# One score product instead of two: softmax by query rows and PE transposes of the weights, in a two-layer graph network kernel

**Profiler page.** The page is one execution under the profiler, slowest core; times in us unless marked ns, Lnnn a source line. Parts: engine busy times, 40 slices in busy tenths (PEclk is TensorE's granted clock), DMA queues, the critical chain, the costliest instruction groups (busy, mean ns, idle before and its releaser), DMA issues.

```text
span 112.1 us, 2494 instructions; the slowest of 8 cores (110.9 to 112.2 us)
## 1 busy us (share of the span) xinstructions
PE 103.3 (92%) x892; PEld 73.2 (65%) x892; DVE 75.1 (67%) x281; ACT 63.7 (57%) x147; POOL 39.0 (35%) x46
## 2 busy tenths in 40 slices
PE   2999999989999999999999999999999999999900
PEld 1257688468996897568657856976966575656800
DVE  2659379697999997767968331969926471446561
ACT  4112699977795273489433559452228865679070
POOL 7009542597961400428000366600007001152600
PEclk9999999999999999999999999999999999999997
DMA  3699989200000000000000000200000020000023
GB/s 78 194 286 292 230 210 314 84 0 3 6 0 0 6 0 0 0 0 0 9 0 0 0 6 0 94 6 0 0 0 6 0 94 0 6 3 0 0 94 97
DMA packets 6158, 5.93 MB, mean 53 GB/s; under 512 B 513, under 2 KB 6145, under 8 KB 6146
## 3 DMA queue, kind: packets, MB, share of 16 engines
q1 hardware_dynamic: 6146, 5.77, 17.7%
HBM read 4.72 MB, written 1.05 MB: 51 GB/s over the span
## 4 chain that ended last, share of the span: by engine, by line
PE 85%; ACT 9%; issue 2%; DVE 1%; POOL 1%; POOLq 0%; DVEq 0%
PE bank L238 8%; PE bank L144 7%; PE bank L278 7%; PE bank L145 7%; PE bank L146 7%; PE bank L258 6%; PE bank L322 6%; PE bank L266 6%; PE bank L178 5%; PE bank L194 5%; PE bank L154 4%; PE bank L261 3%; PE bank L288 3%; PE bank L332 2%; ACT E L602 2%; PE bank L169 2%
## 5 line engine op out<-in xcount | busy, mean ns | idle before, releaser
L737 POOL TENSOR_TENSOR PA<-PT 128x256 f32<-128x256 f32 x17 | 13.0, 780 | 37.4 <-ACT PT L642 37.3
L478 DVE CUSTOM_DVE_ANT_0 SM<-bank,MN 128x256 f32<-128x256 f32 x64 | 22.7, 418 | 1.8 <-PE bank L238 1.8
L642 ACT ACTIVATE PT<-bank 128x512 f32<-128x512 f32 x32 | 17.0, 598 | 11.6 <-PE bank L266 11.6
L733 POOL TENSOR_TENSOR X<-X,HR 128x512 f32<-128x512 f32 x4 | 5.9, 1484 | 14.0 <-ACT HR L616 14.0
L496 DVE TENSOR_TENSOR PA<-PT 128x256 f32<-128x256 f32 x15 | 6.7, 460 | 4.8 <-ACT PT L642 4.5
L178 PE MATMUL bank<-w0s,HT 128*128 128x258 f32 x32 | 9.2, 437 | 0.1
L238 PE MATMUL bank<-KT,QT 32*128 32x256 f32 x128 | 9.2, 400 | 0.0
L724 POOL TENSOR_SCALAR M<-ADJT 128x512 bf16<-128x512 int32 x3 | 6.0, 2003 | 8.6 <-DMA ADJT<-in_adjt 8.5
L154 PE MATMUL bank<-identb 128*128 128x512 bf16 x19 | 6.9, 510 | 2.1 <-POOL identb L693 2.1
L278 PE MATMUL bank<-PT,V 128*32 128x256 f32 x128 | 8.6, 385 | 0.0
L258 PE MATMUL bank<-M,identb 128*128 128x512 bf16 x32 | 8.2, 380 | 0.2 <-ACT PT L642 0.2
(11 more groups left out here) (119 smaller groups left out, 247.3 us busy)
## 6 DMA issues: line engine op xcount, KB each, us to landing
X<-in_x SPq DMA_DIRECT2D x4, 256.0 KB, 5.9
ADJT<-in_adjt SPq DMA_DIRECT2D x4, 256.0 KB, 8.0
ADJ<-in_adj SPq DMA_DIRECT2D x4, 256.0 KB, 8.4
out_dram<-OUT SPq DMA_DIRECT2D x3, 256.0 KB, 2.6
w0s<-in_w SPq DMA_DIRECT2D x1, 256.0 KB, 5.1
raw<-in_wq SPq DMA_DIRECT2D x1, 256.0 KB, 8.4
raw<-in_wk SPq DMA_DIRECT2D x1, 256.0 KB, 9.1
raw<-in_wv SPq DMA_DIRECT2D x1, 256.0 KB, 10.7
```

The costliest lines, as they stand in the source:

```text
L478: last = dve.tensor_tensor_reduce(out=SM[u][:, t, :], in0=ring["s", u, g][:, t * N:(t + 1) * N], in1=MN[g][:, t, :], scale=-1.0, scalar=BI ...
L642: act.activation(flat(PT[u][:, :, :]), ring["st", u, g][:, :], ACT.Exp, scale=SCALE).then_inc(p_exp, 1)
L737: pool.tensor_tensor(PA[u][:, :], PT[u][:, 0, :], PT[u][:, 1, :], ALU.add).then_inc(p_add[FT * g + u // HG], 1)
```

**Old kernel.**

- median time: 114.4 us
- profiled execution, its own time: 114.13 us
- span of its slowest core: 112.2 us (cores 110.9 to 112.2)
- granted TensorE clock, mean: 0.995 on that core
- PE busy: 103.3 us (92%), 892 matmuls
- PE weight loads busy: 73.2 us (65%)
- DVE busy: 75.1 us (67%)
- ACT busy: 63.7 us (57%)
- POOL busy: 39.0 us (35%)

**Task.**

```python
# x: (32, 256, 256) f32, adj: (32, 256, 256) int32, symmetric, diagonal set
def gat(h, W, a, adj):                       # layer 0
    Wh = h @ W
    e = leaky((Wh @ a[:F])[:, :, None] + (Wh @ a[F:])[:, None, :])
    attention = softmax(where(adj > 0, e, -9e15), axis=1)
    return leaky(einsum('bij,bjf->bif', attention, Wh))

def attention(x, adj, Wq, Wk, Wv, Wg, bg):   # layer 1, 8 heads of 32
    q, k, v = heads(x @ Wq.T), heads(x @ Wk.T), heads(x @ Wv.T)
    scores = einsum('bqhd,bkhd->bhqk', q, k) / sqrt(32)
    attn = softmax(where(adj != 0, scores, -inf), axis=-1)
    c = einsum('bhqk,bkhd->bqhd', attn, v)
    gate = sigmoid(concat([c, x]) @ Wg.T + bg)
    return gate * x + (1 - gate) * c

h = relu(layernorm(x)); x = x + gat(h, W, a, adj)
h = relu(layernorm(x)); x = x + attention(h, adj, Wq, Wk, Wv, Wg, bg)
```

**Modification.** The transposed scores, the masks and maxima that PE adds into them, the product with `ones`, the sums of tiles and ACT's inversion by Ln and Exp are gone. The score step by query stays: DVE writes the masked negated scores to SBUF (`SM`) and their minimum to `NM`; ACT takes the exponential of `SM` per row tile with the row sum as accumulated output; DVE takes the reciprocals; POOL (25 heads) or DVE (7 heads) divides the rows; PE transposes each head's four 128x128 blocks; DVE (22 heads) or ACT (10 heads) copies them out of PSUM; the values' product is unchanged and its result is only copied. In layer 0, the two vectors W0·a come from PE (W0 transposed there, then a product with a) instead of a broadcast and four reductions on DVE. The order lists of all engines are new, with 15 instead of 19 filler matmuls at the start.

```diff
+            def w0_transposes(k):
+                pe.wait_ge(w0_in, 16)
+                ps = take(k, "w0t", w0_out, 1)
+                for o in range(FT):
+                    for f in range(FT):
+                        last = pe.transpose(ps[:, o * F + f * P:o * F + (f + 1) * P], w0s[:, f, o * P:(o + 1) * P], ident[:, :])
+                last.then_inc(w0_t, 1)
...
+            def gat_vectors(k):
...
+                for f in range(FT):
+                    for o in range(FT):
+                        last = pe.matmul(ps[:, 2 * f:2 * f + 2], W0T[:, o, f * P:(f + 1) * P], a0c[:, :, o], start=(o == 0), stop=(o == FT - 1))
...
-            def scores_t(o, g, *ks):
...
+            def key_transposes(u, g, k):
+
+                pe.wait_ge(p_norm[u], g + 1)
+                ps = take(k, ("pt", u, g), p_out[u], g + 1)
+                for j in range(T):
+                    for t in range(T):
+                        last = pe.transpose(ps[:, j * N + t * P:j * N + (t + 1) * P], PQ[u][:, t, j * P:(j + 1) * P], ident[:, :])
+                last.then_inc(p_t, 1)
...
+                for r in range(HG):
+                    pe.wait_ge(p_out[HG * o + r], g + 1)
...
+            key_transposes(0, 0, 5); values(1, 1); key_transposes(1, 0, 6); graph_sum(3, 0); key_transposes(2, 0, 2)
+            feature_transposes2(2, 3); key_transposes(3, 0, 6); scores(0, 1, 1, 7, 5, 0); key_transposes(4, 0, 2)
+            qk_product(1, 2, 6); key_transposes(5, 0, 3); qk_product(0, 2, 1); key_transposes(6, 0, 7); values(2, 5)
...
+            key_transposes(5, 3, 3); key_transposes(6, 3, 5); key_transposes(7, 3, 4); weighted(0, 3, 1)
+            weighted(1, 3, 6); gate_c(3, 0); c_transposes(3, 3); gate_c(3, 1)
...
+            def row_inverses(o, g):
+                dve.wait_ge(p_exp, T * (NH * g + HG * (o + 1)))
...
+                dve.reciprocal(RIN[g % 2][:, :, HG * o:HG * (o + 1)], RS[g % 2][:, :, HG * o:HG * (o + 1)]).then_inc(r_inv, 1)
+
+            def row_norm(u, g):
+                dve.wait_ge(r_inv, FT * g + u // HG + 1)
+                for t in range(T):
+                    last = dve.tensor_scalar(PQ[u][:, t, :], PQ[u][:, t, :], RIN[g % 2][:, t, u:u + 1], None, ALU.mult)
+                last.then_inc(p_norm[u], 1)
+
+            def keys_out(u, g):
+                dve.wait_ge(p_t, NH * g + u + 1)
...
+                dve.tensor_copy(flat(PT[u][:, :, :]), ring["pt", u, g][:, :]).then_inc(p_out[u], 1)
...
             def exps(u, g):
-                act.wait_ge(st_mm, FT * g + u // HG + 1)
+                act.wait_ge(s_max, NH * g + u + 1)
...
-                act.activation(flat(PT[u][:, :, :]), ring["st", u, g][:, :], ACT.Exp, scale=SCALE).then_inc(p_exp, 1)
...
+                for t in range(T):
+                    act.activation(PQ[u][:, t, :], SM[u][:, t, :], ACT.Exp, bias=NM[g % 2][:, t, u:u + 1], scale=-1.0,
+                                   accum_out=RS[g % 2][:, t, u:u + 1]).then_inc(p_exp, 1)
...
-            def tile_sum(u, g):
-                pool.wait_ge(p_exp, NH * g + u + 1)
-                pool.tensor_tensor(PA[u][:, :], PT[u][:, 0, :], PT[u][:, 1, :], ALU.add).then_inc(p_add[FT * g + u // HG], 1)
+            def row_norm(u, g):
+                pool.wait_ge(r_inv, FT * g + u // HG + 1)
+                pool.tensor_tensor(PQ[u][:, :, :], PQ[u][:, :, :], RIN[g % 2][:, :, u:u + 1].broadcast_to([P, T, N]), ALU.mult).then_inc(p_norm[u], 1)
```

More of the change, by code:

```diff
@@ L52, in gnn_kernel @@
         ident, identb = sb("ident", [P, P], f32), sb("identb", [P, P], bf16)
-        ones, oner = sb("ones", [P, DK], f32), sb("oner", [P, P], f32r)
+        oner = sb("oner", [P, P], f32r)
         eps = sb("eps", [P, 1], f32)
-        selc, sel = sb("selc", [P, FT], f32), sb("sel", [P, FT, P], f32r)
         wqh, wql = sb("wqh", [P, FT, F], f32r), sb("wql", [P, FT, F], f32r)
@@ L68, in gnn_kernel @@
         ADJ = sbs("ADJ", GRAPHS, [P, T, N], i32)
-        M0, MN, M1 = [sbs(n, GRAPHS, [P, T, N], bf16) for n in ("M0", "MN", "M1")]
+        M0, MN = [sbs(n, GRAPHS, [P, T, N], bf16) for n in ("M0", "MN")]
         XN2 = sbs("XN2", GRAPHS, [P, T, F], f32)
@@ L79, in gnn_kernel @@
         QT, KT = sbs("QT", 2, [P, FT, N], f32), sbs("KT", 2, [P, FT, N], f32)
-        NM = sbs("NM", 2, [P, T, HG, FT], f32)
+        NM, RS, RIN = [sbs(n, 2, [P, T, NH], f32) for n in ("NM", "RS", "RIN")]
         C, G, D = sbs("C", 2, [P, FT, N], f32), sbs("G", 2, [P, T, F], f32), sbs("D", 2, [P, T, F], f32)
         XC, OUT = sbs("XC", 2, [P, T, F], f32), sbs("OUT", 2, [P, T, F], f32)
[L83 to L87, removed]
+        SM, PQ, PT = [sbs(n, NH, [P, T, N], f32) for n in ("SM", "PQ", "PT")]
         bst, mv = sb("bst", [P, 2, GRAPHS, T, 6], f32), sb("mv", [P, 2, GRAPHS, T, 2], f32)
@@ L108, in gnn_kernel @@
         q_mm, k_mm, v_mm, q_out, k_out, v_out = [sem(n) for n in ("q_mm", "k_mm", "v_mm", "q_out", "k_out", "v_out")]
[L109 to L113, removed]
+        mn_made = sems("mn_made", GRAPHS)
+        s_mm, s_max, p_exp, p_t, r_inv = [sem(n) for n in ("s_mm", "s_max", "p_exp", "p_t", "r_inv")]
+        p_norm, p_out = sems("p_norm", NH), sems("p_out", NH)
+        pv_mm, c_out = sem("pv_mm"), sems("c_out", FT)
         z_mm, c_t, z_exp, g_cut, g_log, g_made = [sem(n) for n in ("z_mm", "c_t", "z_exp", "g_cut", "g_log", "g_made")]
@@ L163, in feature_transposes, with vector_columns @@
                 last.then_inc(h_t, 1)
-            def vector_rows(k):
+            def vector_columns(k):
                 pe.wait_ge(a0_in, 16)
-                ps = take(k, "a0", wa_made, 1)
-                pe.matmul(ps[:, :], oner[0:1, :].bitcast(f32), a0r[:, :], start=True, stop=True).then_inc(a0_mm, 1)
+                ps = take(k, "a0", a0_out, 1)
+                for c in range(2 * FT):
+                    last = pe.matmul(ps[:, c:c + 1], a0r[:, c * P:(c + 1) * P], oner[0:1, 0:1].bitcast(f32), start=True, stop=True)
+                last.then_inc(a0_mm, 1)
+            def w0_transposes(k):
[6 more added lines that the diff above has]
+            def gat_vectors(k):
+                pe.wait_ge(a0_out, 1)
+                pe.wait_ge(w0_out, 1)
+                ps = take(k, "wa", wa_made, 1)
+                for f in range(FT):
+                    for o in range(FT):
+                        last = pe.matmul(ps[:, 2 * f:2 * f + 2], W0T[:, o, f * P:(f + 1) * P], a0c[:, :, o], start=(o == 0), stop=(o == FT - 1))
+                last.then_inc(wa_mm, 1)
             def products(t, g, k):
@@ L240, in scores @@
                 last.then_inc(s_mm, 1)
[L242 to L247, removed]
-            def scores_t(o, g, *ks):
-                if o == 0:
[L252 to L256, removed]
-                for r in range(HG):
[L258 to L262, removed]
+            def key_transposes(u, g, k):
[5 more added lines that the diff above has]
+                last.then_inc(p_t, 1)
@@ L263, in scores_t, with weighted @@
+            def weighted(o, g, k):
+                if o == 0:
+                    pe.wait_ge(v_out, g + 1)
+                for r in range(HG):
+                    pe.wait_ge(p_out[HG * o + r], g + 1)
+                ps = take(k, ("pv", o, g), c_out[o], g + 1)
                 for t in range(T):
                     for r in range(HG):
-                        d = slice(r * DK, (r + 1) * DK)
-                        last = pe.matmul(ps[r][:, t * N:(t + 1) * N], KT[g % 2][d, o, t * P:(t + 1) * P], QT[g % 2][d, o, :],
-                                         start=False, stop=(t == T - 1))
@@ L268, in scores_t @@
[L268 to L288, removed]
+                        last = pe.matmul(ps[r * DK:(r + 1) * DK, 0:N], V[g][:, t, o * P + r * DK:o * P + (r + 1) * DK],
+                                         PT[HG * o + r][:, t, :], start=(t == 0), stop=(t == T - 1))
@@ L327, in c_transposes @@
             def c_transposes(g, k):
-                pe.wait_ge(c_out, FT * (g + 1))
+                for o in range(FT):
+                    pe.wait_ge(c_out[o], g + 1)
                 ps = take(k, ("c", g), xc_made, g + 1)
@@ L340, in _ @@
[L340 to L354, removed]
+            pe.wait_ge(c_made, 6)
@@ new lines, in _ @@
+            keep_warm(4, 0); vector_columns(0); keep_warm(3, 1); w0_transposes(1); feature_transposes(0, 2)
+            gat_vectors(3); keep_warm(2, 4); products(0, 0, 4); feature_transposes(1, 5); products(1, 0, 6)
+            products(0, 1, 7); feature_transposes(2, 0); sibling_rows(0, 1); products(1, 1, 2); keep_warm(2, 3)
+            feature_transposes(3, 3); keep_warm(2, 4); sibling_rows(1, 4); products(0, 2, 5); products(1, 2, 6)
+            graph_sum(0, 7); keep_warm(2, 1); products(0, 3, 1); graph_sum(1, 2); products(1, 3, 0); bias_rows(4)
@@ new lines, in _ @@
+            feature_transposes2(0, 3); sibling_rows(2, 7); sibling_rows(3, 2); qk_product(1, 0, 5)
+            feature_transposes2(1, 6); qk_product(0, 0, 1); values(0, 0); scores(0, 0, 3, 7, 2, 5)
```

(126 more changed lines are left out.)

94 lines of the change are left out of this document (22 added, 72 removed).

**Estimate beforehand.** The prediction took TensorE (PE) to bound the kernel where the change acts. From 114.4 us it took PE's net saving of 7.9, then added 3 for waits and 2 for a longer end: 111.5 us, range 107.0 to 116.5.

**Effect.** Change in run time: +2.7%.

The changed kernel takes 117.2 us (median of 4 runs, 116.69 to 118.08) against 114.25 us for the kernel before in the same session (113.86 to 114.42): a ratio of 1.027, 95% interval 1.020 to 1.034. It is slower by 2.7%; the forecast was 111.5 us.

The account below looks back on a forecast made before the run.

Parts of the forecast that it names:

- the price of the divisions: DVE's row divisions: seven heads at two times 0.53 us each, 7.4 us of added DVE work.
- the 85 of the forecast: DVE's total busy time in the changed kernel, put at about 85 us, nearly all the increase behind the first scores.
- The start should be about even: Start of the kernel: with the GAT vectors off DVE, no time gained or lost, about even.
- PE's saving of 7.9 us: PE's net busy time: 23.9 us of work removed, 16.0 us of transposes added, so 7.9 us less.
- The 128 transposes: Work added to PE: 128 transposes of 128x128 at 0.125 us each, 16.0 us.
- the product with ones: Row sums by ones on PE, removed by the change: 4.9 us busy counted as saved.
- 3 us were given back for them: PE's waits for SM, copies and exponentials, since DVE has little room: 3 us of PE's gain lost.
- the end was to be 2 us longer: After the last scores: maxima, exponentials, division, transposes and copies before the last weighted sum, about 2 us more.
- The way to the other side: PE's queue waits for key transposes, 2.5 us per graph, 10 us in all; 118.5 us; chance of slower 0.26.
- PE is the bound when the others follow: PE, 103.3 us busy of a 112.2 us span, bounds the kernel where the change acts; time taken off it counts.
- ACT's exponentials: Exponentials per row tile with a sum on ACT: 64 at 0.5 us each, 32 us instead of 17.
- the copies of 128x512: Copies added to DVE: 22 of 128x512 at 0.68 us each, 15 us.

**Why the prediction was wrong.**

The forecast was 111.5 us with a range of 107.0 to 116.5; the kernel took 117.2 against 114.25 before. It named a saving on PE of about the right size and missed two costs: one as large as the gain of 2.9 us that it forecast, the other nearly twice that.

- **The main cause: DVE's row divisions collide with POOL's.** The step of the forecast that failed is the price of the divisions: two times 0.53 us per head, 7.4 us for DVE's seven heads, from two row scalings of the kernel before. Those two were a mixture: the first took about 0.36 us and the second 0.69, with a mask on POOL running until 17.9 us beside it, and the mean of both was taken as the price. In the changed kernel one reciprocal releases both engines at once. Ten of DVE's 14 divisions met one of POOL's and took 1.13 or 1.24 us, the four that met none 0.34; the mean is 0.94 us, 12.5 us busy. With the divisions written so that they don't collide (an accumulated output added, same quotients) they took 0.477 us each and the kernel 111.5 us instead of 117.2. With POOL's divisions cut to one column and DVE's unchanged, DVE's took 0.355 us and the kernel 110.3. The loss on DVE was 6.5 us (14 times 0.465), and 5.5 us of it reached the end. Without the collision DVE was busy for 84.4 us, close to the 85 of the forecast; with it for 91.6.
- **Why so much of it reached the end.** DVE works through one list in order, and behind the divisions stand steps for which PE or ACT waits: in one place two divisions and two normalisations took 3.7 us, and 1.3 with POOL's divisions cut to one column; PE stood still for 1.8 us there. Between the first scores and the end of the last weighted sum PE was idle for 6.1 us of 70.8; without the collision for 1.7 of 65.1.
- **"The start should be about even" failed.** The forecast counted the four reductions for the two vectors W0·a that were taken off DVE, and not the chain that replaced them on PE. The first product of layer 0 started at 11.3 us instead of 9.35 and the first scores at 36.4 instead of 32.8. With the vectors put back on DVE the kernel took 114.5 us instead of 117.2, scores at 33.5; with the vectors alone moved to PE in the kernel before, that one took 116.9 instead of 114.0. That is 2.5 to 2.9 us. Only 0.9 to 1.5 us of it shows on the cores where PE was at full pace early; the rest goes with PE working longer at half pace on the others (last section).
- **PE's saving of 7.9 us was somewhat oversized.** Between the first scores and the last weighted sum, with the same steps counted, PE's busy time fell by 6.5 us. The 128 transposes were not the miss: taken at 0.125 us each, 16.0 us, they filled 16.0 us in the changed kernel, counted from the start of each product to the start of the next. Counted so, the product with ones had filled 4.4 us and not the 4.9 that it was busy, and the products of the weights with the values, which were left as they were, grew from 7.1 to 7.9 us.
- **The waits: 3 us were given back for them, and the end was to be 2 us longer.** The idle time of PE in that stretch rose by 5.7 us, of which 4.4 went with the collision, so without it 3 us would have been too much. The longer way of the last heads shows ahead of the last weighted sums, as a wait of 1.7 us for the last copy (0.9 without the collision); behind them the end is as long as before (8.1 us, against 9.5 with 1.7 us of gate products that now stand earlier).
- **The way to the other side was named with 118.5 us, by PE waiting 2.5 us in every graph for its key transposes.** The time was near by luck, for the reason was another: in the whole span PE waited 0.8 us directly for divided rows. The load of DVE, which was the argument for it, wasn't the bound: with its divisions cut to one column, 3.8 us less of them than in the form without collision, the kernel took 111.7 us, no less than 111.5.
- **What held:** ACT's exponentials (0.5 us each, 31.7 us in all), the copies of 128x512 (0.68 us, 14.5 us), and that PE is the bound when the others follow (without the collision it was busy for 63.4 of the 65.1 us from the first scores to the last weighted sum). With both losses undone together the kernel took 109.0 us against 114.0, ratio 0.955: scores once, by query, is worth 5 us here, and the kernel as changed spent 8 on two side decisions. That 109.0 lies 2.5 us below the forecast, which had counted neither loss: its other terms were too cautious.

The Trainium skill, SBUF — State Buffer, section "Who interferes with whom", says that a VectorE (DVE) `tensor_scalar` in a two-port mode and a GpSimd (POOL) instruction exclude each other for a whole instruction, and that the form that also writes its accumulator doesn't enter such a mode. The runs agree: in the changed kernel the plain form took between 0.34 and 1.24 us, with POOL nearly quiet 0.355 on average, and 474 to 481 ns in the accumulator form. That the plain form ran in such a mode is not shown here otherwise. The same section says that with two SBUF inputs VectorE contends with a GpSimd instruction that reads SBUF. The residual add on DVE, with both inputs in SBUF, agrees in part: of its four, the one beside POOL's divisions took 1.33 us after the change and 0.68 with those cut to one column, but two ran beside mask steps of POOL, which read SBUF too, and took 0.68 like the one with nothing beside it, on all eight cores. That every loser waits for a whole instruction isn't settled by these traces alone: the ten long divisions, each ending 0.15 us after one of POOL's, fit it, while the one-column ones took 0.2 us beside a running division of POOL.

**What to carry to other kernels.**

When work is split between DVE and POOL, don't let one signal start both on SBUF data: durations from a trace in which they ran apart don't hold, and here DVE's divisions, not POOL's, paid. Give DVE the steps that read PSUM, or a form that doesn't collide, and compare the shortest with the mean duration of a group, since a wide gap is the sign of it. A few tiny products on a serial chain at the start cost what whole products cost; before moving such a chain, write down when its last link lets the first large product go.

**What the runs showed of the hardware that was not expected.**

- **Beside DVE's divisions only DVE pays.** POOL's division took 1084 ns beside DVE's colliding ones and 1080 ns beside the others; DVE's took 942 and 477. In each pair DVE's first division starts 0.04 us ahead of POOL's, as far as the trace can be trusted on POOL, and it still took 1.24 us: starting first didn't spare it. The wait is inside DVE's reported duration, so no idle time shows it: DVE looked 91.6 us busy. POOL isn't always spared: one of its 25 divisions, beside the residual add on DVE and the step behind that, took 1.49 us in both runs.
- **A longer instruction was the faster one.** The accumulated output makes a division 0.477 us instead of 0.34 undisturbed, and took 5.5 us off the kernel.
- **PE worked at half pace for longer, and not on all cores.** At the start a filler of 128x512 comes every 0.43 us in both kernels, and later every 0.21 us, which is 512 columns at 1.2 and at 2.4 GHz, although the granted clock reads 1.00 in both stretches. On the cores shown here the pace changed at about 12.0 us before and 14.9 after. Until then there are in the kernel before products with 258 columns and 512-column fillers, in the changed kernel also the sixteen products with one or two columns. By the pace of their products, the eight cores of the kernel before changed between 9.5 and 12.0 us (spans 110.9 to 112.2, the earliest the shortest). In the changed kernel four cores changed between 8.5 and 9.5 us (spans 112.7 to 113.1) and four between 13.3 and 14.9 (114.6 to 115.3). With the vectors moved to PE in the kernel before the same split appears (8.5 to 9.7 us, spans 111.7 to 112.4; 13.7 to 14.9, spans 114.1 to 114.7), and with them back on DVE in the changed kernel it is gone (8.6 to 10.8 us, spans 111.1 to 112.4). The time of a run is that of its slowest core, so the late ones count. Between cores that changed by 9.7 us the vectors cost about 0.9 us in the kernel before and 1.5 in the changed one; what is left of the 2.5 to 2.9 us goes with the later change of pace. Why some cores changed early and others late is not shown.
